# Attention block on 8 cores: the bias table's hidden layer on TensorE, and the opening stage in another order

## The edit

The hidden layer's inputs are no longer built by VectorE and GpSimd as elementwise sums: TensorE makes them from the steps and the first layer's weights (split into two f16 rows), 6 tiles of 1024 columns with up to 128 hidden units on the partitions instead of 8 chunks on 96, and ScalarE's Gelu reads PSUM. The image is loaded in halves on two queues; the first normalisation goes half by half. GpSimd multiplies and splits the query and key weights, which VectorE and ScalarE did. The weights are loaded in four parts, with the small `b2c` transfers behind the query and key parts. The first pair's bias tile is loaded in two parts (columns from 1024 on, then the rest), all on one queue. The orders of all engines are new.

```diff
-    qkh0.0 qkh1.0 qkh0.1 qk0.0 qk1.0 qk0.1 m0.0 m0.1 m0.2 m0.3 v0 m0.4 m0.5 m0.6 m0.7 v1 ct0 m1.0 m1.1 v2 s0.0 s0.1
...
+    pre0 pre1 pre2 ta0 pre3 mean0.0 pre4 mean0.1 pre5 ta1 tb0 ta2 var0.0 ta3 tb1 rstd0.0 qka0.0 qka1.0 qka0.1 qkb0.0
+    qkb1.0 var0.1 qkb0.1 qkc0.0 rstd0.1 qkc1.0 qkc0.1 qk0.0 qk1.0 qk0.1 v0 m0.0 m0.1 m0.2 m0.3 m0.4 m0.5 m0.6 m0.7
+    qkh1.1 qk1.1 ct0 v1 m1.0 m1.1 m1.2 s0.0 s0.1 s0.2 s0.3 m1.3 m1.4 pv0.0 s0.4 m1.5 pv0.2 m1.6 m1.7 pv0.1 s0.5 m2.0
...
-    qk0.0 qk1.0 m0.0 qk0.1 m0.1 m0.2 m0.3 v0 m0.4 m0.5 m0.6 m0.7 v1 m1.0 m1.1 v2 s0.0 s0.2 s0.3 m1.2 m1.3 qk1.1 v3
...
+    qk0.0 qk1.0 qk0.1 v0 m0.0 m0.1 m0.2 m0.3 m0.4 m0.5 m0.6 m0.7 qk1.1 v1 m1.0 m1.1 m1.2 s0.0 s0.2 s0.3 m1.3 m1.4
...
+HIDDEN = ((0, 0), (0, 1), (1, 0), (0, 2), (0, 3), (1, 1))
...
+    def load_bias(eng, p, first, end, done):
+
+        for r in range(RT):
+            src = bass.AP(tab.tensor, tab.offset + 2 * p * PTS + r * PITCH + first, [[1, WD], [PTS, 2], [1, end - first]])
+            eng.dma_start(bias[r * WD:(r + 1) * WD, p % 2, :, first:end], src).then_inc(done, 16)
+
+    def load_x(eng, f):
+        for k in range(KC):
+            eng.dma_start(t[:, k, half(f)], x_v[:, k, half(f)]).then_inc(x_in[f][k], 16)
+
+    def save_table(eng, parts):
+        for c in parts:
+            eng.dma_start(tab.rearrange("h (r c n) -> c h r n", r=2, c=RT)[c], tab_s[c * 32:c * 32 + HEADS, :, :])\
+                .then_inc(S["tab_out"], 16)
...
+            sp.dma_start(w1r, mlp_w1.rearrange("(o k) n -> o k n", o=1)).then_inc(S["w1_in"], 16)
+            column = mlp_b1.rearrange("(n a) -> n a", a=1)
+            sp.dma_start(b1c[:, 0:1], column[0:P]).then_inc(S["mlp_in"], 16)
+            load_x(sp, 1)
+            for rows_b in (slice(0, SEAT), slice(SEAT, P)):
+                sp.dma_start(b1c[rows_b, 1:2], column[P:MLP]).then_inc(S["mlp_in"], 16)
+            sp.wait_ge(S["pads"], 2)
+            sp.dma_start(w2p[:, 0, 0:HEADS], mlp_w2[0:P]).then_inc(S["mlp2_in"], 16)
+            for rows_b in (slice(0, SEAT), slice(SEAT, P)):
+                sp.dma_start(w2p[rows_b, 1, 0:HEADS], mlp_w2[P:MLP]).then_inc(S["mlp2_in"], 16)
+            wqkv = qkv_w.rearrange("(k p) n -> p k n", p=P)
             for k in range(KC):
-                sp.dma_start(t[:, k, :], x_v[:, k, :]).then_inc(x_in[k], 16)
-            sp.wait_ge(S["pads"], 2)
-            sp.dma_start(w2p[:, :, 0:HEADS], mlp_w2.rearrange("(a p) n -> p a n", a=2)).then_inc(S["mlp2_in"], 16)
+                sp.dma_start(wtmp[:, k, 0:2 * C], wqkv[:, k, 0:2 * C]).then_inc(wqkv_in[k], 16)
             for c in range(RT):
                 sp.dma_start(b2c[c * 32:c * 32 + HEADS, :], mlp_b2.rearrange("(p a) -> p a", a=1))\
                     .then_inc(S["mlp2_in"], 16)
-            sp.dma_start(wtmp, qkv_w.rearrange("(k p) n -> p k n", p=P)).then_inc(S["wqkv_in"], 16)
+            sp.dma_start(wtmp[:, :, 2 * C:], wqkv[:, :, 2 * C:]).then_inc(S["wqkv_v_in"], 16)
...
             sp.wait_ge(S["tab_ready"], 2)
-            for c in range(RT):
-                sp.dma_start(tab.rearrange("h (r c n) -> c h r n", r=2, c=RT)[c], tab_s[c * 32:c * 32 + HEADS, :, :])\
-                    .then_inc(S["tab_out"], 16)
+            save_table(sp, range(RT // 2))
             sp.wait_ge(S["tab_out"], 16 * RT)
-            load_bias(sp, 0, range(RT // 2))
-            load_bias(sp, 1, range(RT))
+            load_bias(sp, 0, HEAD_ROWS, ROW, bias_in[0])
+            load_bias(sp, 0, 0, HEAD_ROWS, bias_rest)
+            load_bias(sp, 1, 0, ROW, bias_in[1])
...
-        for c in range(1, TCH, 2):
-            pre_chunk(pool, nc.gpsimd, c)
-
...
+        def high_weights(k):
+            src, high, _ = weight_views(k, 0)
+            pool.wait_ge(wqkv_in[k], 16)
+            nc.gpsimd.tensor_scalar(src, src, WS, None, ALU.mult).then_inc(S["lifted"], 1)
+            pool.wait_ge(S["lifted"], k + 1)
+            nc.gpsimd.tensor_copy(high, src).then_inc(S["wh_ready"], 1)
+
+        def low_weights(k, a):
             src, high, rest = weight_views(k, a)
+            pool.wait_ge(S["wh_ready"], PARTS.index((k, a)) + 1)
             nc.gpsimd.tensor_tensor(rest, src, high, ALU.subtract).then_inc(S["wl_ready"], 1)
 
-        pool.wait_ge(S["tab_made"], TCH)
+        high_weights(0)
+        high_weights(1)
+        high_weights(2)
+        for k in range(KC):
+            low_weights(k, 0)
+        remainder(pool, nc.gpsimd, 0, 0, 0, "xl_pool")
+        pool.wait_ge(S["wqkv_v_in"], 16)
+        nc.gpsimd.tensor_scalar(wtmp[:, :, 2 * C:], wtmp[:, :, 2 * C:], WS, None, ALU.mult).then_inc(S["lifted"], 1)
+        remainder(pool, nc.gpsimd, 0, 1, 0, "xl_pool")
+        for k in range(KC):
+            low_weights(k, QKC)
         nc.gpsimd.memset(v[:, :, :, D:], 1.0).then_inc(S["ones"], 1)
...
+        def hidden_inputs(q):
+
+            b, n = HIDDEN[q]
+            buf, done = taken(pe, ("pre", q))
...
+            parts = (slice(0, SEAT), slice(SEAT, P)) if b else (slice(0, P),)
+            for e in range(2):
+                for k in range(2):
+                    for i, to in enumerate(parts):
+                        c = 2 * (len(parts) * n + i) + e
+                        step = steps[:, c * TDY:(c + 1) * TDY].unsqueeze(2) if k == 0 else steps.unsqueeze(1)
+                        last = nc.tensor.matmul(buf[to, half(e)], w1p[:, k, P:MLP] if b else w1p[:, k, 0:P],
+                                                step.to_broadcast([WS1, TDY, PITCH]), start=k == 0, stop=k == 1)
+            last.then_inc(done, 1)
+
+        def table_first(n):
+
+            q = HIDDEN.index((0, n))
+            if n == 0:
+                pe.wait_ge(S["mlp2_in"], 16 * (RT + 3))
+            read(pe, ("pre", q))
+            for e in range(2):
+                c = 2 * n + e
+                g = 32 * (c % RT)
+                nc.tensor.matmul(acc[g:g + 32, c // RT, :], w2p[:, 0, :], hid[q][:, half(e)], start=True, stop=False)
+
+        def table_rest(n):
+            q = HIDDEN.index((1, n))
+            read(pe, ("pre", q))
+            for e in range(2):
+                for i in range(2):
+                    c = 4 * n + 2 * i + e
+                    g, of = 32 * (c % RT), seat(i)
+                    last = nc.tensor.matmul(acc[g:g + 32, c // RT, :], w2p[of, 1, :], hid[q][of, half(e)], start=False,
+                                            stop=True)
             last.then_inc(S["tab_made"], 1)
...
+        def project_part(s, p, part):
+
+            buf, _ = taken(pe, ("qk", s, p)) if part == 0 else (tiles[PLACE["qk", s, p][0]], None)
+            at = (s * PAIRS + p) * P
+            for n, (w, x_s, k) in enumerate(terms):
+                if n // KC != part:
+                    continue
...
+                nc.tensor.matmul(buf[:, half(0)], w[:, k, at:at + P], xn[:, x_s, k, half(0)],
+                                 start=n == 0, stop=n == len(terms) - 1)
+
...
+            if u == 0:
+                read(pe, ("v", j // 2))
...
-        pe.wait_ge(S["consts"], 3)
-        pe.wait_ge(S["mlp2_in"], 16 * (RT + 1))
-        for c in range(TCH):
-            table_chunk(c)
-        for f in range(2):
-            means(0, f)
-        for f in range(2):
-            variances(0, f)
-        pe.wait_ge(S["masks"], 4)
-        for f in range(2):
-            spread_rstd(0, f)
-        does = {"qkh": project_first, "qk": project_second, "v": project_v, "m": max_scores, "ct": turn_maxima, "s": scores, "pv": values,
+        pe.wait_ge(S["consts"], 1)
+        keep_clock(KEEP)
...
-        for c in range(TCH):
-            act.wait_ge(pre_ready[c % 2], c // 2 + 1)
-            nc.scalar.activation(hid[c], pre[c].rearrange("p a y x -> p a (y x)"), ACT.Gelu).then_inc(S["hid_ready"], 1)
-        for f in range(2):
-            for k in range(KC):
-                square(0, f, k)
-        act.wait_ge(S["tab_out"], 16 * RT)
-        load_bias(act, 0, range(RT // 2, RT))
-        act.wait_ge(S["wqkv_in"], 16)
-        high_weights(PARTS[0:KC])
-        for f in range(2):
-            deviation(0, f)
-        for f in range(2):
-            for k in range(KC):
-                high_part(0, f, k)
-        high_weights(PARTS[KC:])
+        load_x(act, 0)
+        act.wait_ge(S["w1_in"], 16)
+        act.wait_ge(S["iotas"], 2)
+        nc.scalar.activation(w1p[0:1, :, :], w1r, ACT.Copy, scale=STEP).then_inc(S["w1_high"], 1)
+
+        def hidden_out(q):
+            buf, done = filled(act, ("pre", q))
+            if q == 0:
+                act.wait_ge(S["mlp_in"], 48)
+            b = HIDDEN[q][0]
+            nc.scalar.activation(hid[q], buf[:, :], ACT.Gelu, bias=b1c[:, b:b + 1], scale=1.0 / 32.0).then_inc(done, 1)
+
+        for q in range(len(HIDDEN) - 1):
+            hidden_out(q)
+        for k in range(KC):
+            square(0, 0, k)
+        hidden_out(len(HIDDEN) - 1)
+        act.wait_ge(S["consts"], 3)
+        deviation(0, 0)
+        for k in range(KC):
+            square(0, 1, k)
```

(166 more changed lines are left out.)

86 lines of the change are left out of this document (17 added, 69 removed).

## The program it belongs to

```python
# x: (8, 384, 32, 32); 8 heads of 48; n = 1024 tokens
rel = (coords[:, None] - coords[None]) / 31             # relative place of two tokens
bias = gelu(rel @ mlp_w1 + mlp_b1) @ mlp_w2 + mlp_b2    # hidden 192, one value per head
t = layernorm_over_channels(x)                          # eps 1e-6
q, k, v = split(t @ qkv_w + qkv_b)
x = x + softmax(q @ k.T * 48**-0.5 + bias) @ v @ proj_w + proj_b
x = x + bitlinear(gelu(bitlinear(layernorm(x), W1, b1)), W2, b2)
# bitlinear: signs of W less its group's mean; the result is scaled by the largest of a group of images and clipped
```

## The kernel as it stood

| | before |
|---|---|
| time, median | 362.83 us |
| profiled execution: its own time, and the span of its slowest core | 362.04 us, 360.3 us |
| TensorE busy (matmuls), share of the span | 312.9 us, 87% |
| VectorE, ScalarE, GpSimd busy | 274.8, 195.8, 106.9 us |
| mean granted TensorE clock of the 8 cores | 0.957 to 0.962 |
| first matmul of the projections begins at (timeline) | 34.90 us |
| first `m` matmul, and its step on VectorE, begin at | 48.64, 49.80 us |
| first score step `s0.0` on VectorE begins at (chain of waits) | 70.67 us |
| one `m` step on VectorE, 128x1024 | 1239 ns, x64 |
| one `v` tile on TensorE (18 matmuls, chain of waits) | 3.04 to 3.11 us |

### Profiler output for the unedited kernel

One profiled execution on the slowest core, in us unless ns is written; L12 is line 12 of the kernel. 1 busy time (PEld: TensorE's weight loads), 2 busy tenths in 40 slices (PEclk: granted clock), 3 DMA queues, 4 the chain that ended last, 5 costly groups with the idle time before them and its releaser, 6 DMA issues.

```text
span 360.3 us, 4510 instructions; the slowest of 8 cores (357.1 to 360.3 us)
## 1 busy us (share of the span) xinstructions
PE 312.9 (87%) x1696; PEld 123.8 (34%) x1696; DVE 274.8 (76%) x402; ACT 195.8 (54%) x253; POOL 106.9 (30%) x97
## 2 busy tenths in 40 slices
PE   0458968999999998999899999789999999898960
PEld 0117323442322332232232433234354554543420
DVE  6987777769669677988989799645719775599947
ACT  3646330154455374667768777886543665696020
POOL 6805520022022022288603887165002010000003
PEclk9995998999999999999899999999989999999995
DMA  6919999100000892807944600000000000000004
GB/s 120 268 21 220 240 213 194 5 0 1 2 0 1 162 217 58 264 1 132 208 95 140 191 2 1 2 0 2 0 0 2 0 2 0 2 2 0 0 0 175
DMA packets 11941, 26.50 MB, mean 74 GB/s; under 512 B 6864, under 2 KB 8912, under 8 KB 10896
## 3 DMA queue, kind: packets, MB, share of 16 engines
q1 hardware_dynamic: 9616, 24.22, 28.8%
q10 hardware_dynamic: 2304, 2.00, 2.5%
HBM read 24.47 MB, written 1.70 MB: 73 GB/s over the span
## 4 chain that ended last, share of the span: by engine, by line
PE 63%; DVE 10%; ACT 10%; DMA 8%; issue 4%; ACTq 2%; SPq 2%; DVEq 0%
PE acc L693 11%; PE ring L760 9%; PE ring L778 9%; PE ring L677 8%; DMA bias<-tab 6%; PE ring L627 6%; PE ring L740 5%; PE ring L659 4%; PE ring L647 4%; ACT zp L866 3%; ACT xn L904 3%; DMA bias<-L_conv_mlp_b 2%; PE acc L584 2%; DVE ring L1043 2%; ACTq L853 1%
## 5 line engine op out<-in xcount | busy, mean ns | idle before, releaser
L1043 DVE CUSTOM_DVE_ANT_1 ring<-ring,bias 128x1024 f32<-128x1024 f32 x64 | 77.6, 1239 | 11.7 <-PE ring L659 9.8
L866 ACT ACTIVATE zp<-zp 128x1024 f32<-128x1024 f32 x64 | 66.1, 1050 | 22.4 <-issue 10.4
L693 PE MATMUL acc<-zp,v 128*64 128x512 f32 x256 | 68.8, 620 | 2.6 <-ACT zp L866 2.6
L561 POOL TENSOR_TENSOR zp<-zp,bias 128x1024 f32<-128x1024 f32 x16 | 37.8, 2362 | 107.5 <-ACT zp L859 107.5
L1050 DVE TENSOR_TENSOR zp<-ring,bias 128x1024 f32<-128x1024 f32 x48 | 58.0, 1220 | 10.0 <-PE ring L677 8.9
L677 PE MATMUL ring<-qk 64*128 64x512 f16 x384 | 53.8, 382 | 0.5 <-DVE zp L1050 0.2
L659 PE MATMUL ring<-qk 64*128 64x512 f16 x128 | 35.5, 384 | 6.6 <-DVE qk L1020 2.3
L627 PE MATMUL ring<-xn,room 128*128 128x512 f16 x144 | 34.3, 387 | 0.7 <-DVE xn L363 0.7
L760 PE MATMUL ring<-xn,room 128*128 128x512 f16 x144 | 31.7, 379 | 0.0
L677 PEld LDWEIGHTS ring<-qk 64*128 64x128 f16 x384 | 17.1, 95 | 37.2 <-issue 12.5
L859 ACT ACTIVATE zp<-ring 128x1024 f32<-128x1024 f32 x16 | 16.4, 1023 | 18.6 <-PE ring L677 16.9
(11 more groups left out here) (149 smaller groups left out, 436.7 us busy)
## 6 DMA issues: line engine op xcount, KB each, us to landing
bias<-tab SPq DMA_DIRECT2D x14, 952.0 KB, 18.5
room<-L_ffn_W SPq DMA_DIRECT2D x2, 2304.0 KB, 11.0
bias<-tab ACTq DMA_DIRECT2D x2, 952.0 KB, 16.2
room<-L_conv_qkv_w SPq DMA_DIRECT2D x1, 1728.0 KB, 11.8
t<-x SPq DMA_DIRECT2D x3, 512.0 KB, 7.2
out<-t SPq DMA_DIRECT2D x6, 256.0 KB, 2.0
qk<-L_conv_proj_w SPq DMA_DIRECT2D x2, 288.0 KB, 5.2
qk<-ct ACTq DMA_DIRECT2D x16, 1.0 KB
```

Source lines behind the costliest of these rows:

```text
L561: nc.gpsimd.tensor_tensor(scores, scores, score_bias(u, j), ALU.add).then_inc(S["pool_added"], 1)
L693: last = nc.tensor.matmul(acc[SEAT * hh:SEAT * (hh + 1), f, :], v[:, j, 2 * p + hh, :], zp[:, (u * NT + j) % Z, hh, :], start=first, stop= ...
L866: nc.scalar.activation(probs(u, j), probs(u, j), ACT.Exp, scale=SCALE).then_inc(S["p_ready"], 1)
L1043: nc.vector.tensor_tensor_reduce(out=image(buf[:, :]), in0=image(buf[:, :]), in1=max_bias(u, hh, i), scale=1.0, scalar=-3.0e38, op0=ALU.ad ...
```

## Expected

The prediction took the opening chain up to the first score step as the bound: that step starts some 4 us earlier, at about 67 us, so 362.8 less about 4 us gives 358.8 us; range 354.5 to 363.0.

## Timing with the edit

Slower: a run takes 6.5% more time than it did.

The changed kernel takes 386.1 us (median of 4 runs, 385.0 to 387.3) against 362.7 us: 1.065 times as long, interval 1.062 to 1.068. The profiled execution took 385.68 us, the span of its slowest core (core 4) is 383.7 us.

A forecast was written before the change was run, and what follows sets the result against it.

The forecast's parts named there:

- TensorE's work behind the opening stays the same: After the opening: TensorE nearly always busy, same work, so the first score's start decides; about 67 us, some 4 us earlier.
- the first means end at 19.5 us: Opening: one table step, one hidden tile and the first mean end at about 19.5 us, against 21.6 us for both means.
- the projections start 12 us later, at 31.5 us: Opening: one half instead of two before the projections costs about 12 us instead of 13.3; they start 3 us earlier.
- The small transfer of the table's second bias: Opening: behind 1.18 MB of weights it lands some 3 us later, at about 16.5 us, and the first table step waits.
- the table step, hidden tile and mean that were priced at 3 us: Opening, TensorE behind the small transfer: from about 16.5 us to about 19.5 us.
- 18 us pass from the first maximum to the first score: VectorE: 8 + 3 maxima and three other steps take about 18 us, against 20.9 us before; first score about 67 us.
- the bias tile is no rival by much: Table written some 6 us later; tile's first part lands at about 46 to 48 us, first maximum at about 49.5 us.
- The other way that was named: Small transfer at 19 us or later, table and bias tile after it: first maximum 53 us, about 364 us; slower 0.15.

## Review

### Why the prediction was wrong

The prediction was 358.8 us, and the time is 386.1 us against 362.7 us before. Two of its steps failed: it took TensorE's list in the opening at full speed, and it took the new orders behind the opening as free. The new opening alone, with the old orders, makes the kernel 15.1 us slower, the new orders alone, with the old opening, 13.4 us. The largest single cause that a run shows is in the opening: TensorE comes to its list there out of a wait and works through it at half its clock, in 17.1 us where a core at full clock took 10.2 us, which makes the first maximum some 6 us late. How the cost of the orders divides is open.

**That TensorE's work behind the opening stays the same, so that only the start of the first score counts.** The work is the same, its order is not. The old opening with the new orders takes 376.0 us, 13.4 us more than before, and the new opening with the old orders 377.7 us, 15.1 us more; both together 23.4 us, which is less than their sum: with the new orders in place the opening adds 10.4 us to the median span, with the old ones 13.8 us. The carrying itself is sound: with the old orders the opening's delay is 13.6 us at the first score of unit 1 and 13.8 us at the end. What the new orders do is read from the trace in part. VectorE waits 8.0 us for the softmax sums of units 1, 3 and 6, before not at all: unit 1's now stand behind a weight load that starts 2.2 us ahead of them, unit 3's are asked for 7.4 us after their issue instead of 16.7 us, unit 6's after 1.0 us instead of 3.3 us. The orders also put eight maxima in a row, behind which 18 matmuls take 6.3 us at a granted clock of 0.61 instead of 3.9 us at full clock, and between 60 and 300 us the granted clock is 0.95 to 0.98 on the cores instead of 0.99, by estimate some 4.6 us of full-speed time. Holding two loads back for the sums took the first two waits away, gained 1.7 us at the scores of unit 4 and made new waits for the last tile, 380.0 us in all; what each wait is worth, what the clock costs there, and the 4.7 us that go in the last units, stays open.

**That the first means end at 19.5 us and the projections start 12 us later, at 31.5 us.** The means end at 21.95 us and the projections start at 39.6 us. This is the main loss of the opening. The small transfer of the table's second bias, for which TensorE's list waits, was forecast well (16.5 us; 16.2 us measured), in part by luck, since 1.18 MB at 290 GB/s is 4.1 us and not 3. But I priced the list behind it by the matmuls of the kernel before, where the last two of the means' four matmuls took 1.07 us. Here the two of one mean took 2.00 us, and the table step, hidden tile and mean that were priced at 3 us took 5.7 us. Table steps, hidden tiles and means all stand in that list ahead of the variances: 17.1 us from the first table step to the end of the first variances, without a wait. With 13 filler matmuls in TensorE's wait the same list took 10.2 us on a core whose granted clock was 1.00, and six of eight cores came to the first maximum at 54.7 to 57.1 us instead of 62.2 us; the two that were at 0.50 within the list stayed at 61.1 and 63.8 us. So about 6 us of the 10.3 us by which the new opening delays that step are the clock, on the same orders; at the end the filler was worth 4.2 us. The transfer's place is worth 1.8 us there (60.4 us with it ahead of the weights) and 3.5 us at the end. The remaining 2 us or so weren't tried; in the chain ScalarE spends 2.3 us issuing the table's stores between the first variances and the image's high part.

**That 18 us pass from the first maximum to the first score.** It was 21.6 us. VectorE's steps were counted, its wait was not: it waits 6 us for a projection that TensorE begins only behind the maxima and that takes 5.3 us instead of 3.9.

**That the bias tile is no rival by much.** Right at the first maximum, which follows the first `v` tile in the chain, though not by the times given: on the slowest core the tile's load was issued at 40.4 us against 26.0 us before, 14 us later and not 6, and the first part landed at 57.7 us instead of 46 to 48 us. It stayed 4.5 us ahead of the first maximum only because that slipped by 13 us against the forecast. I took the late transfer of the maxima, 6.3 us in the chain, for the cause of the late first score; with the load of the second pair's tile held back until they had landed, they took 1.6 us and the first score stayed at 83.4 us. With the old orders the chain has 7.7 us of it; whether it binds there was not tried.

The other way that was named, slower by a transfer at 19 us or later, is not what happened: the transfer came in time and the engine behind it was slow.

### What to carry to other kernels

Moving work from idle engines to TensorE in an opening stage is priced at the speed TensorE will have there, which here was half of what rows of the same shape showed in the opening of the kernel before. Compare two rows of the same shape, and see what the engine did ahead of them. A new order of steps is a change of its own even where it moves no work: look up when each small transfer is consumed after its issue, and which large loads are in flight then. A load that is held back for a small transfer must have slack itself: the two bias tiles held back here only moved the wait.

### What the hardware showed that I had not expected

TensorE stayed at half speed through a stretch in which it never waited. On core 5 of the changed kernel the windows give:

```profile
16.00:32.00 16.00, 16.00 (x40) 2.94 (x36) 5.97 (x8) 4.91 (x6) 10.44 (x7) 0.50 0.06 9
```

Busy in 16.00 of 16 us, at a granted clock of 0.50, which is 1.2 of 2.4 GHz. Ahead of it this core had done its hidden tiles until 8.1 us, their matmuls 0.215 us apart, and then waited 7.3 us for the transfer; the table steps, hidden tiles and means behind the wait did not bring the clock back before 32 us. The other seven cores show the same double times, the slowest among them, though its row for 20 to 30 us reads 1.00: durations decide there. With the filler core 7 rose to full clock and fell to 0.50 again within the list, at about 20 us, without a wait in the list; 1.1 us of waiting for the transfer stood ahead of it. The Trainium skill, page "TensorE: Matmul & The Clock Gate", Part 1, gives the start-to-start time of a 512-column matmul as 426.7 ns at the low clock and 215.7 ns at the high one; this trace agrees: inside a group of four such matmuls most starts are 427 ns apart here and 215 to 226 ns apart on a core at 1.00, and the groups take 1.82 us and 0.97 us.

A transfer of 1 KB that lands 1.6 us after its issue on free DMA engines took 6.3 to 7.7 us behind bias tiles that are loaded in pieces of up to 952 KB, though it was on another queue than they.
